# A selective-scan block: B's rows spread over the partitions by DMA instead of by matmul

**Profile.** The page is one execution under the profiler, slowest core; times in us unless marked ns, Lnnn a source line. Parts: engine busy times, 40 slices in busy tenths (PEclk is TensorE's granted clock), DMA queues, the critical chain, the costliest instruction groups (busy, mean ns, idle before and its releaser), DMA issues. The chain is left out here.

```text
span 621.3 us, 6420 instructions
## 1 busy us (share of the span) xinstructions
PE 502.5 (81%) x1536; PEld 237.4 (38%) x1536; DVE 559.2 (90%) x1034; ACT 368.1 (59%) x639; POOL 462.9 (75%) x436
## 2 busy tenths in 40 slices
PE   3746978977798699979988899889997987689592
PEld 2312423433343244333444434343434334245461
DVE  3059999999999999999999999999999999894846
ACT  3472755294629475677468736957576745361463
POOL 3136868776878786888899897889799978778623
PEclk9969979997999899999999999989999998799797
DMA  3051133112311231013221130221122222100000
GB/s 75 17 171 62 41 103 102 68 42 92 106 69 36 97 107 68 34 70 102 68 85 38 68 119 25 83 100 58 61 86 75 81 68 85 34 2 1 17 26 26
DMA packets 27588, 41.41 MB, mean 67 GB/s; under 512 B 5718, under 2 KB 19232, under 8 KB 27552
## 3 DMA queue, kind: packets, MB, share of 16 engines
q1 hardware_dynamic: 27552, 41.02, 20.2%
HBM read 38.65 MB, written 2.36 MB: 66 GB/s over the span
## 5 line engine op out<-in xcount | busy, mean ns | idle before, releaser
L610 POOL TENSOR_TENSOR prod<-h,csb 128x1024 f32<-128x1024 f32 x128 | 302.5, 2365 | 79.6 <-issue 47.4
L1355 PE MATMUL y_ps<-prod,ident 128*128 128x512 f32 x512 | 250.3, 614 | 1.5 <-DVE yg L967 1.5
L781 ACT ACTIVATE decay<-dt,nega 128x512 f32<-128x512 f32 x256 | 167.0, 711 | 13.0 <-DVE h L1041 12.8
L1355 PEld LDWEIGHTS y_ps<-prod,ident 128*128 128x128 f32 x512 | 100.9, 198 | 84.2 <-issue 79.0
L1346 PE MATMUL b_ps<-S,sel 99*128 99x512 bf16 x128 | 51.5, 404 | 55.3 <-DVE h L1041 55.1
L1033 DVE TENSOR_TENSOR bu_ps<-b_ps,dx 128x512 f32<-128x512 f32 x128 | 86.5, 676 | 6.3 <-PE b_ps L1346 3.3
L1033 DVE TENSOR_TENSOR b_ps<-b_ps,dx 128x512 f32<-128x512 f32 x128 | 87.9, 686 | 0.5 <-POOL dx L554 0.5
L1041 DVE TENSOR_TENSOR_SCAN h<-decay,carry,bu_ps 128x512 f32<-128x512 f32 x64 | 81.2, 1269 | 0.0
L1041 DVE TENSOR_TENSOR_SCAN h<-decay,carry,b_ps 128x512 f32<-128x512 f32 x64 | 80.2, 1253 | 0.0
L1041 DVE TENSOR_TENSOR_SCAN h<-decay,bu_ps 128x512 f32<-128x512 f32 x64 | 77.3, 1208 | 0.0
L1041 DVE TENSOR_TENSOR_SCAN h<-decay,b_ps 128x512 f32<-128x512 f32 x64 | 76.3, 1192 | 0.0
(11 more groups left out here) (186 smaller groups left out, 666.5 us busy)
## 6 DMA issues: line engine op xcount, KB each, us to landing
csb<-c_rows SPq DMA_DIRECT2D x64, 512.0 KB, 3.7
xa<-in_L_attn_x_dram SPq DMA_DIRECT2D x8, 256.0 KB, 5.0
xres<-in_L_attn_x_dram SPq DMA_DIRECT2D x8, 256.0 KB, 4.8
out_dram<-ob SPq DMA_DIRECT2D x6, 256.0 KB, 2.5
out_dram<-ob SPq DMA_DIRECT2D x4, 128.0 KB, 1.8
win_n<-in_L_attn_W_in_dram SPq DMA_DIRECT2D x1, 256.0 KB, 3.0
c_rows<-coef SPq DMA_DIRECT2D x8, 32.0 KB, 1.6
w<-in_L_ffn_W_dram SPq DMA_DIRECT2D x3, 48.0 KB
```

What stands on the lines that cost most here:

```text
L610: last = nc.gpsimd.tensor_tensor(prod[:, u % RING, :, :], h[:, u % RING, :, :], cbc, ALU.mult)
L781: nc.scalar.activation(decay[:, place, i, :], dt[:, par, i, :], ACT.Exp, scale=nega[:, i, u:u + 1]).then_inc(s["decay_ready"], 1)
L1355: last = nc.tensor.matmul(y_ps[i][:, :], ident[:, :], prod[:, u % RING, i, :], start=(u == 0), stop=(u == NS - 1))
```

**Old kernel.**

| What | Value |
|---|---|
| median of 3 runs | 623.82 us (622.98 to 625.13) |
| the profiled execution: its time, its span | 623.12 us, 621.3 us |
| VectorE (DVE) busy | 559.2 us, 90% of the span |
| TensorE (PE) busy | 502.5 us, 81% |
| GpSimd (POOL) busy | 462.9 us, 75% |
| ScalarE (ACT) busy | 368.1 us, 59% |
| DMA engines busy | 20.2% of 16 engines' span |
| first and last product h * C start | 43.8 us, 566.5 us |

**Computes.**

```python
xc = silu(conv(x_s) + conv_b)               # 256 channels
params = xc @ W_x.T                         # per token: 16 B, 16 C, 1 log_dt
dt = softplus(log_dt @ W_dt.T + b_dt)
A_bar = exp(dt[..., None] * A)
Bu = dt[..., None] * B_coef[:, :, None, :] * xc[..., None]
def step(h, inp):
    Ab, bu, c = inp
    h = Ab * h + bu
    return h, einsum('bds,bs->bd', h, c)    # y: sum over the 16 states
```

**Change tried.** The coefficients go to SBUF once, B and C together, and from there to DRAM; both come back by broadcast DMA. B gets a ring of three SBUF buffers of two states each. The split into bf16 pieces, the selecting matrix and the spreading matmuls go. The multiplications read B and dx from SBUF, and write two PSUM banks, one per half, that the scans read as before. `ld`, which spreads log_dt, is now a matmul of xc with a widened column of W_x. A bank that B held is now the fourth of the working banks.

```diff
-B_BANKS = 2
-W_BANKS = 3
+W_BANKS = 4
+B_RING = 3
...
+        bsb = sb("bsb", [128, B_RING, CU, T])
+        coef = sb("coef", [2 * NS, T])
+        bc_rows = nc.dram_tensor("bc_rows", (2, 2, NS, T), F32, kind="Internal").ap()
...
-        bu_ps = psum("bu_ps", [128, T])
-        b_ps = [psum(f"b_ps{i}", [128, T]) for i in range(B_BANKS)]
+        bu_ps = [psum(f"bu_ps{i}", [128, T]) for i in range(HALVES)]
...
+            def b_load(k):
+                def piece_(n, par):
+                    group = n * (NS // CU) + k
+                    sp_.wait_ge(s["bc_stored"], 16 * (n + 1))
+                    wait_unit(sp_, "bu_ready", 0, (group - B_RING) * CU + CU - 1, HALVES)
+                    rows = bc_rows[par, 0, CU * k:CU * (k + 1), :].unsqueeze(0).broadcast_to([128, CU, T])
+                    sp_.dma_start(bsb[:, group % B_RING, :, :], rows).then_inc(s[f"b_loaded{group % B_RING}"], 16)
+                return piece_
...
-            def rem1_(n, par):
-
-                wait(dve, "a_hi", n)
-                nc.vector.scalar_tensor_tensor(out=rem1[:, :], in0=hib[:, :], scalar=later[:, 0:1],
-                                               in1=W["wx"][0:ROWS, :], op0=ALU.mult, op1=ALU.add).then_inc(s["a_rem1"], 1)
-
-            def S_(n, par):
-
-                wait(dve, "a_mid", n)
-                wait(dve, "b_ready", n - 2)
-                nc.vector.scalar_tensor_tensor(out=S[:, par, :], in0=mib[:, :], scalar=later[:, 1:2], in1=rem1[:, :],
-                                               op0=ALU.mult, op1=ALU.add).then_inc(s["a_S"], 1)
...
-                b = b_ps[u % B_BANKS]
-                bu = (bu_ps, b)
-                wait_unit(dve, "b_ready", n, u)
+                group = (n * NS + u) // CU
+                dve.wait_ge(s[f"b_loaded{group % B_RING}"], 16 * (group // B_RING + 1))
+                b = bsb[:, group % B_RING, u % CU, :]
                 for i in range(HALVES):
                     if u == 0:
                         wait(dve, "a_dx", n, i + 1)
-                    if i == 0:
-                        wait_unit(dve, "scanned", n, u - 1, HALVES, 1)
-                    nc.vector.tensor_tensor(bu[i][:, :], b[:, :], dx[:, par, i, :], ALU.mult).then_inc(s["bu_ready"], 1)
+                    wait_unit(dve, "scanned", n, u - 1, HALVES, i + 1)
+                    nc.vector.tensor_tensor(bu_ps[i][:, :], b, dx[:, par, i, :], ALU.mult).then_inc(s["bu_ready"], 1)
...
-                wait(pe, "a_S", n)
+                wait(pe, "a_silu", n, 1)
                 take("ld", "a_dt", n)
-                nc.tensor.matmul(W["ld"][:, :], sel[:, NS, :], S[:, par, :], start=True, stop=True)\
-                    .then_inc(s["a_ld"], 1)
+                for i in range(HALVES):
+                    last = nc.tensor.matmul(W["ld"][:, :], wldT[:, i, :], xc[:, par, i, :],
+                                            start=(i == 0), stop=(i == HALVES - 1))
+                last.then_inc(s["a_ld"], 1)
...
-            def spread(n, par, u):
-
-                if u == 0:
-                    wait(pe, "a_S", n)
-                wait_unit(pe, "scanned", n, u - B_BANKS, HALVES)
-                nc.tensor.matmul(b_ps[u % B_BANKS][:, :], sel[:, u, :], S[:, par, :], start=True, stop=True)\
-                    .then_inc(s["b_ready"], 1)
```

More of the change, by code:

```diff
@@ L35 @@
 COEF = 2 * NS + 1
-PIECES = 3
-ROWS = PIECES * COEF
 PG = 3
@@ L75, in build @@
         wx_n = sb("wx_n", [COEF, DI])
-        wxT = sb("wxT", [128, HALVES, PIECES, COEF])
+        wxT = sb("wxT", [128, HALVES, COEF])
+        wldT = sb("wldT", [128, HALVES, 128])
         gcol = sb("gcol", [DM, 1])
@@ L85, in build @@
         nega = sb("nega", [128, HALVES, NS])
-        unit_of = sb("unit_of", [ROWS, COEF], BF16)
-        sel = sb("sel", [ROWS, NS + 1, 128], BF16)
         spread9 = sb("spread9", [PATHS, GROUPS, PG, PR], BF16)
-        later = sb("later", [ROWS, PIECES - 1])
         mk = sb("mk", [DM, 3])
@@ L111, in build @@
         xc = sb("xc", [128, 2, HALVES, T])
[L112 to L115, removed]
         dt = sb("dt", [128, 2, HALVES, T])
@@ L121, in build @@
         csb = sb("csb", [128, C_RING, CU, T])
-        coef = sb("coef", [COEF, T])
-        c_rows = nc.dram_tensor("c_rows", (2, NS, T), F32, kind="Internal").ap()
+        bsb = sb("bsb", [128, B_RING, CU, T])
+        coef = sb("coef", [2 * NS, T])
+        bc_rows = nc.dram_tensor("bc_rows", (2, 2, NS, T), F32, kind="Internal").ap()
         h = sb("h", [128, RING, HALVES, T])
@@ L168, in build @@
         y_ps = [y_all[:, i, :] for i in range(HALVES)]
-        bu_ps = psum("bu_ps", [128, T])
-        b_ps = [psum(f"b_ps{i}", [128, T]) for i in range(B_BANKS)]
+        bu_ps = [psum(f"bu_ps{i}", [128, T]) for i in range(HALVES)]
         w_banks = [psum(f"w_ps{i}", [128, T]) for i in range(W_BANKS)]
         names = """front_loaded consts_loaded win_loaded xa_loaded0 xa_loaded1 xres_loaded0 xres_loaded1 ob_free
-            ident_ready sel_ready pool_const taps_ready wT_done wT_copied aexp_ready vec_const
-            a_stats a_mv a_rstd a_xr a_tr a_xT a_zx a_zxc a_silu a_zs a_wx a_coef a_hi a_rem1 a_mid a_S a_ld a_dt a_dx diag_ready
-            b_ready bu_ready decay_ready c_stored c_loaded0 c_loaded1 c_loaded2 c_loaded3 scanned prod_ready y_added y_skip yg_ready
+            ident_ready pool_const taps_ready wT_done wT_copied wx_copied aexp_ready vec_const
+            a_stats a_mv a_rstd a_xr a_tr a_xT a_zx a_zxc a_silu a_zs a_wx a_coef a_ld a_dt a_dx diag_ready
+            bu_ready decay_ready bc_stored b_loaded0 b_loaded1 b_loaded2 c_loaded0 c_loaded1 c_loaded2 c_loaded3 scanned prod_ready y_added y_skip yg_ready
             c1_wout c1_rr c1_stats c1_mv c1_rs c1_n c1_x1 c1_xstats c1_xmv c1_xrs c1_xf c1_tr c1_xfT
@@ L186, in build @@
         PER = dict(a_rstd=3, a_zx=2 * HALVES, a_zxc=HALVES, a_zs=HALVES, a_dt=HALVES, a_dx=HALVES,
-                   b_ready=NS, bu_ready=NS * HALVES, decay_ready=NS * HALVES,
+                   bu_ready=NS * HALVES, decay_ready=NS * HALVES,
                    scanned=NS * HALVES, prod_ready=NS, y_added=NS,
@@ L221, in build @@
                 ["wx"],
-                [],
+                ["ld"],
                 ["w2a"],
                 ["w2b"],
-                ["ld", "c1_tr"],
+                ["c1_tr"],
                 ["mix"],
@@ L239, in build @@
                 ["a_xT", "mask_2", "c1_n"],
-                ["coef", "hi"],
+                ["coef"],
                 [],
-                ["mid"],
+                [],
                 ["c1_xf"],
@@ L258, in build @@
                 [],
-                ["rem1", "c1_xstats"],
-                ["S"],
+                ["c1_xstats"],
+                [],
                 [],
@@ L285, in build @@
             "sync": [
-                [],
+                ["b_load3"],
                 ["c_load3"],
-                [],
+                ["b_load4"],
                 ["c_load4"],
-                ["c2_out"],
+                ["b_load5", "c2_out"],
                 ["c_load5"],
-                [],
+                ["b_load6"],
                 ["c_load6"],
-                ["c_store"],
+                ["bc_store", "b_load7"],
                 ["c_load7"],
-                [],
+                ["b_load0"],
                 ["c_load0"],
-                [],
+                ["b_load1"],
                 ["c_load1"],
-                [],
+                ["b_load2"],
                 ["c_load2"],
@@ L315, in build @@
                      "c2_rs@4 hm_0@5 hm_1@5", "hm_2@5", "c2_gb@4", ""],
-            "sync": ["", "c_load3@7", "", "c_load4@7", "c2_out@3", "c_load5@7", "", "c_load6@7", "", "c_load7@7", "", "",
-                     "", "", "", ""],
+            "sync": ["b_load3@7", "c_load3@7", "b_load4@7", "c_load4@7", "b_load5@7 c2_out@3", "c_load5@7", "b_load6@7",
+                     "c_load6@7", "b_load7@7", "c_load7@7", "", "", "", "", "", ""],
         }
@@ L342, in build @@
         WIN_BANKS = -(-(TAPS * HALVES + HALVES) // NT)
-        setup_banks = y_ps + [bu_ps] + b_ps
+        setup_banks = y_ps + bu_ps + w_banks[-1:]
         IN_W = ("a_tr zx0a zx1a zx2 zx3 wx ld c1_wout c1_tr mix c2_o1 c2_score c2_ohT w1_0 w1_1 w1_2 mask_0 mask_1 mask_2"
@@ L347, in build @@
         W_BANK_OF = {name: i % W_BANKS for i, name in enumerate(p for row in PLAN["pe"] for p in row if p in IN_W)}
-        all_banks = w_banks + b_ps + [bu_ps] + y_ps
+        all_banks = w_banks + bu_ps + y_ps
         Y_BANKS = (len(all_banks) - 2, len(all_banks) - 1)
@@ L365, in stage_of @@
                 return "a0"
-            if name in ("c_load3", "c_load4", "c_load5", "c_load6", "c_load7", "skip"):
+            if name == "skip" or name[1:6] == "_load" and int(name[6]) >= 3:
                 return "b"
@@ L484, in unit, with bc_store @@
                         load_xa(n + 2, n % 2)
-            def c_store(n, par):
+            def bc_store(n, par):
                 wait(sp_, "a_coef", n)
```

(59 more changed lines are left out.)

**After the run.** Run time went up by 29.3%.

The kernel became slower: 806.45 us (806.17 to 808.49) against 623.82 us, a ratio of 1.293 (95% interval 1.290 to 1.296). The span of the profiled execution grew by 184.6 us, from 621.3 to 805.9 us.

What follows compares the result with a forecast made beforehand. The prediction took GpSimd, unable to overlap the multiplications, as the bound: 462.9 us busy plus 151 of multiplications is 614, with 79 of other idle time 693, with about 22 of handing over 715 us; range 645 to 835.

Steps and rivals of the forecast that it cites:

- this collision: VectorE's 256 multiplications, now reading two SBUF tensors, shut out GpSimd or wait for it; one overlapped product took 2.72 us, not 2.37.
- The sum: GpSimd's 462.9 us and 151 us of multiplications can't overlap, 614 us; other idle time gives 693, handing over 715.
- 22 us of handing over: Between VectorE and GpSimd: about 22 us for handing over, added to 693 us to make 715.
- The product that slips in between: A GpSimd product between the two multiplications of every state: 1.2, 2.37 and 2.25 us in sequence, kernel about 830 us.
- 745: Time in us of 128 states with 1.2, 2.37 and 2.25 us following each other, before start and tail.
- The rest of the change is free: The 128 spreading matmuls leave TensorE, which isn't the limit; extra loads come groups ahead, DMA engines a fifth busy.
- the splitting saves about 12 us: On VectorE, two splitting operations per chunk go; sixteen at 0.72 us are worth 11.6 us.

**Why the prediction was wrong: right way, half the size.**

The prediction said 715 us, 91 us slower, with 645 to 835 us as the range. The kernel took 806.45 us, 183 us slower. The main cause: with B in SBUF, all 256 multiplications of VectorE read two SBUF tensors, and such an instruction does not run beside GpSimd's work on SBUF. They took 377 us instead of 174, nearly all of the difference being time in which a product of GpSimd held them. The prediction named this collision, but its sum had half the cost, and put it on the other engine.

- *Multiplications with both inputs in SBUF and GpSimd's work on SBUF shut each other out.* Right. With everything else of the change kept and one input taken from PSUM, the kernel took 609.67 us. With nothing changed in the kernel before but the inputs of the multiplications, both now from SBUF, it took 788.53 us. The trace before already had the sign: a GpSimd product that started during an operation on two SBUF tensors took 2.72 us instead of 2.37. The Trainium skill, SBUF — State Buffer, section Who interferes with whom, states the rule: a VectorE instruction with two SBUF inputs contends with a GpSimd instruction that reads SBUF. The Trainium skill, SBUF — State Buffer, section SBUF: two separate sides, adds that whichever starts first keeps the other out for its whole length. By that rule a copy of two elements has to wait as a long product does, and the trace agrees: GpSimd's copy of the carry went from 187 to 638 ns on average. On the order the traces do not always agree: with the two multiplications made one, a product that began 0.71 us after a multiplication, which an earlier GpSimd operation was holding, went ahead of it, and the multiplication took 4.17 us instead of 1.23.
- *The sum: GpSimd's 463 us plus 151 us of multiplications, its idle time before products filled up, and 22 us of handing over.* This is the step that failed. It made GpSimd the engine that sets the pace, at work or shut out nearly all the time, and gave VectorE no waiting of its own: a product was to find room beside the scans, which do not shut GpSimd out. The 22 us had no row behind them either. In the trace after, a product becomes ready when the scans of its state end, just when VectorE starts the first multiplication of the next state. It goes in between the two multiplications, and the second ends 2.75 us after the first: the pair takes 3.42 us instead of 1.2. Then the scans run while GpSimd has nothing to do. Over the kernel the multiplications grew from 174 to 377 us; GpSimd's own busy time grew by only 78 us, and its idle time grew too, from 158 to 265 us, where the sum had it shrink. With the two multiplications made one instruction, so that no product fits between, the kernel took 715.79 us; with a wait that sends the product behind both, it took 699.65 us. So half of the 183 us or somewhat more was the place of the product. That these times lie near 715 is luck and doesn't make the sum right: with the one wide multiplication VectorE still waited for products, and GpSimd was busy 580 us, not 463, since part of the waiting fell to it.
- *The product that slips in between, about 830 us, was only the far end of the range.* It was the case that happened, a little milder (806 us): a product held the second multiplication in 70 of the 128 states, by 2.2 us on average, and in 42 states the first, by 1.1 us, mostly being partly through when the multiplications came. The figure of 830 itself is loose: in the kernel before, some 95 us lie ahead of the first state (43.8 us to its product, less the 3.4 of a state) and behind the last (621.3 less 566.5), which makes 745 about 840. The trace before could have told: VectorE began its next operation at 208.23 us, about when its scans ended, and GpSimd its product at 208.44. A product that asks during the first of two multiplications goes ahead of the second.
- *The rest of the change is free, and the splitting saves about 12 us.* Right. With one input in PSUM, the change is worth 14 us against the kernel before (609.67 to 623.94 us, measured together), and VectorE's busy time falls by 12.6 us. The way of B through DRAM costs one wait of 17.6 us at the start, in place of one of 12.6 us for the splitting.

**What to carry to other kernels.**

Ahead of moving an operand from PSUM to SBUF, look at what GpSimd does beside it: here a two-input VectorE instruction with one input in PSUM ran beside GpSimd (0.68 us on average), and one with both in SBUF took turns with it (1.47 us). When they must take turns, the order decides the price: keep VectorE's colliding instructions together, as one wide instruction or by letting GpSimd wait for the last of them, so that GpSimd's long ones fall beside instructions that do not collide. Even then a long one that other work makes late collides again: the better of the two ways of ordering left the kernel at 700 us, against 610 us with one input in PSUM. And look for such waiting in the spread of durations (min, median, max), not in the idle time of the engine that is held.

**What the runs showed that was not expected.**

- This waiting is counted as busy time. VectorE read as 93% busy in the slow kernel and 90% before, while about 200 of its 751 us were the time by which the multiplications had grown; the median of 689 ns against a mean of 1471 ns gave it away.
- An added wait made the kernel 13% faster (806.45 to 699.65 us), by keeping GpSimd's long product from going in between two multiplications.
- VectorE gained nothing from reading SBUF in place of PSUM: where GpSimd didn't interfere, a 128x512 multiplication took 0.67 us with both inputs in SBUF, and 0.68 us on average with one in PSUM.
- TensorE has 104 matmuls fewer (the 128 that spread B are gone, those for log_dt went from 8 to 32) and is busy 65 us more (502.5 to 567.2 us). Its mean granted clock, a mean over its two levels of 1.2 and 2.4 GHz, fell from 0.946 to 0.834 of full speed, while its busy share fell from 81% to 70%. It didn't set the time: VectorE is busy over 99% of the stretch from 140 to 740 us.
